# Attention values of the second layer with probabilities as the stationary operand

## The diff under test

"values" now takes blocks of 128 keys x 128 queries of the probabilities as stationary operand, and moves the values, 64 columns of the head and a column of ones behind the high part. y comes out by rows (queries on partitions), with its sum in column 64, in two banks. "norm_y" inverts the sums and multiplies, "turn_y" turns the pair's four blocks back through the ring, and ScalarE copies them to yT. "sums", "rec", "rec_out", "rec_in" and "divide" are gone with their buffers. The first norm of the second layer is put into the end of the first layer's program; the loads of the later weights are issued by SyncE, the casts of identity and masks are done by GpSimd, and w_kvu is split after the turn of the first batch. ORDER1 is a new list with the new steps, starting at another point of the cycle.

```diff
+    steps = steps[:first - 8] + [("snT", 0, 0)] + steps[first - 8:]
+    last = steps.index(("combine", batches - 1, 0))
+    after = steps.index(("combine", batches - 1, 3)) + 1
+    return (steps[:last] + [("first_norm", batches - 1, 0)] + steps[last:after] + [("first_scale", batches - 1, 0)]
+            + steps[after:])
...
+                if name == "first_norm":
+                    dve.wait_ge(early.x_loaded.sem, early.x_loaded.at(0, 16))
+                    for t in range(TB):
+                        nc.vector.bn_stats(early.stats[:, t], early.x_in[:, t]).then_inc(early.stats_ok.sem, 1)
+                    dve.wait_ge(early.stats_ok.sem, early.stats_ok.at(0, TB))
+                    release(dve, dve_passed)
+                    for t in range(TB):
+                        nc.vector.bn_aggr(early.mv[:, t], early.stats[:, t]).then_inc(early.stats_ok.sem, 1)
+                    dve.wait_ge(early.stats_ok.sem, early.stats_ok.at(0, 2 * TB))
+                    nc.vector.tensor_scalar(early.var_eps[:], early.mv[:, :, 1], EPS, None, ALU.add
+                                            ).then_inc(early.stats_ok.sem, 1)
+                if name == "first_scale":
+                    dve.wait_ge(early.rstd_ok.sem, early.rstd_ok.at(0, 1))
+                    nc.vector.scalar_tensor_tensor(out=early.shift[:], in0=early.mv[:, :, 0], scalar=-1.0,
+                                                   in1=early.rstd[:], op0=ALU.mult, op1=ALU.mult
+                                                   ).then_inc(early.stats_ok.sem, 1)
...
-HALVES = ((0, 3), (1, 2))
+VW = HD1 + 1
...
-        ps_out = ctx.enter_context(nc.psum_tensor("l1_ps_out", [P, T], F32))
-        ps_sum = ctx.enter_context(nc.psum_tensor("l1_ps_sum", [P, 2, T // 2], F32))
+        ps_out = ctx.enter_context(nc.psum_tensor("l1_ps_out", [P, 2, TB, P], F32))
...
-        v = sb("v", [P, TB, 2, H * HD1], F16)
+        v_hi = sb("v_hi", [P, TB, H, VW], F16)
+        v_lo = sb("v_lo", [P, TB, H * HD1], F16)
...
-        rec = sb("rec", [P, T // 2])
-        y_rec = sb("y_rec", [P, 2, 2, T // 2])
+        y_rec = sb("y_rec", [P, 2, TB])
+        y_n = sb("y_n", [P, 2, TB, P])
...
+            for parts, sem in zip(late_loads, (up_loaded, down_loaded, out_loaded)):
+                for dst, src in parts:
+                    sp.dma_start(dst, src).then_inc(sem, 16)
...
-                if name == "rec_out":
-                    k = 2 * b + n
-                    sp.wait_ge(rec_ok.sem, rec_ok.at(k, 2))
-                    if k >= 2:
-                        release(sp, sp_passed)
-                        sp.wait_ge(rec_in.sem, rec_in.at(2 * k - 2, 0))
-                    sp.dma_start(rec_dram[k % 2], rec[:]).then_inc(rec_out.sem, 16)
-                if name == "rec_in":
-                    k = 4 * b + n
-                    sp.wait_ge(rec_out.sem, rec_out.at(k // 2, 16))
-                    if k:
-                        release(sp, sp_passed)
-                        sp.wait_ge(y_div.sem, y_div.at(2 * k, 0))
-                    rows = rec_dram[k // 2 % 2].rearrange("(r f j) q -> r f j q", r=2, f=2)
-                    for r in range(2):
-                        sp.dma_start(y_rec[HD1 * r:HD1 * r + HD1],
-                                     rows[r, :, 2 * (n % 2):2 * (n % 2) + 2].partition_broadcast(HD1)
-                                     ).then_inc(rec_in.sem, 16)
...
+            pool.wait_ge(early.loaded, early.all)
+            nc.gpsimd.tensor_copy(ident_h[:], ident[:]).then_inc(cast_ok, 1)
+            nc.gpsimd.tensor_copy(later_h[:], masks[:, 0:2]).then_inc(cast_ok, 1)
+            nc.gpsimd.tensor_copy(mask_h[:], masks[:, 2]).then_inc(cast_ok, 1)
+            pool.wait_ge(cast_ok, 3)
+            for r in range(2):
+                rows = slice(HD1 * r, HD1 * r + HD1)
+                nc.gpsimd.tensor_copy(ident_2[rows], ident[rows, rows]).then_inc(cast_ok, 1)
+            pool.wait_ge(cast_ok, 5)
+            nc.gpsimd.memset(k_b[HD1:P], SHIFT).then_inc(prep_pool, 1)
+            nc.gpsimd.memset(q_b[HD1:P], P_SHIFT).then_inc(prep_pool, 1)
+            pool.wait_ge(prep_pool, 3)
...
-            high_weights(split_in[:4])
+            high_weights(split_in[:3])
...
-                if name == "values":
+                if name == "turn_y":
+                    bank = full(act, f"turn_y{b}_{n}")
                     if b and n % SET == 0:
                         filling(act, f"out{b - 1}_{n // SET}")
                     if not (b or n):
                         act.wait_ge(weights_lo, len(split_in) + len(split_late))
-                    act.wait_ge(pv_done.sem, pv_done.at(PAIRS * b + n, 1))
-                    nc.scalar.activation(yT[:, n], ps_out[:], ACT.Copy, scale=1.0 / V_SCALE).then_inc(y_ok.sem, 1)
+                    nc.scalar.activation(yT[:, n], bank, ACT.Copy, scale=1.0 / V_SCALE).then_inc(drained["act"], 1)
...
+            nc.vector.memset(v_hi[:, :, :, HD1:VW], 1.0).then_inc(prep, 1)
...
-                if name == "xnT" and b == 0:
-                    low_weights(split_in[3:4], 3)
-                    casts()
-                if name == "gate" and b == 0:
-                    low_weights(split_in[4:], 4)
...
+                if name == "xnT" and b == 0:
+                    low_weights(split_in[3:], 3)
...
-                if name == "rec":
-                    k = 2 * b + n
-                    dve.wait_ge(summed.sem, summed.at(PAIRS * b + SET * n + SET, 0))
-                    if k:
-                        dve.wait_ge(rec_out.sem, rec_out.at(k, 0))
-                    for half in range(2):
-                        cols = slice(P * half, P * half + P)
-                        nc.vector.reciprocal(rec[:, cols], ps_sum[:, n, cols]).then_inc(rec_ok.sem, 1)
-                if name == "divide":
+                if name == "norm_y":
                     p = PAIRS * b + n
-                    dve.wait_ge(y_ok.sem, y_ok.at(p, 1))
-                    dve.wait_ge(rec_in.sem, rec_in.at(p // 2, 32))
-                    y = yT[:, n].rearrange("p (c q) -> p c q", q=P)
-                    for f, (c, d) in enumerate(HALVES):
-                        part = y[:, c:d + 1:d - c]
-                        ins = nc.vector.tensor_tensor(part, part, y_rec[:, f, n % 2].rearrange("p (c q) -> p c q", q=P),
-                                                      ALU.mult)
-                    ins.then_inc(y_div.sem, 1)
+                    dve.wait_ge(pv_done.sem, pv_done.at(p, 1))
+                    nc.vector.reciprocal(y_rec[:], ps_out[:, :, :, HD1]).then_inc(rec_ok.sem, 1)
+                    dve.wait_ge(rec_ok.sem, rec_ok.at(p, 1))
+                    if p >= 2:
+                        b_old, n_old = divmod(p - 2, PAIRS)
+                        filling(dve, f"turn_y{b_old}_{n_old}")
+                    nc.vector.tensor_tensor(y_n[:, n % 2].rearrange("p t (r d) -> p r t d", r=2), ps_out[:, :, :, 0:HD1],
+                                            y_rec[:].unsqueeze(3).to_broadcast([P, 2, TB, HD1]), ALU.mult
+                                            ).then_inc(y_ok.sem, 1)
...
-                    pieces = sorted([(k, r, u, c) for u in range(5) for r, k, c in EXP1[u]])
-                    for k in range(TB):
-                        for cv, cp in ((0, 0), (0, 1), (1, 0)):
-                            for _, r, u, c in [x for x in pieces if x[0] == k]:
-                                h = 2 * n + r
-                                ins = pe.matmul(ps_out[HD1 * r:HD1 * r + HD1, k * P:T],
-                                                v[:, k, cv, h * HD1:h * HD1 + HD1],
-                                                probs[:, n % 2, cp, u, c:c + T - k * P],
-                                                start=(k + cv + cp == 0), stop=(k == TB - 1 and cv == 1))
+                    where = {(r, k): (u, c) for u in range(5) for r, k, c in EXP1[u]}
+                    for r in range(2):
+                        h = 2 * n + r
+                        for t in range(TB):
+                            for k in range(t + 1):
+                                u, c = where[r, k]
+                                c += (t - k) * P
+                                hi, lo = [probs[:, n % 2, part, u, c:c + P] for part in range(2)]
+                                pe.matmul(ps_out[:, r, t, 0:VW], hi, v_hi[:, k, h], start=(k == 0), stop=False)
+                                pe.matmul(ps_out[:, r, t, 0:HD1], hi, v_lo[:, k, h * HD1:h * HD1 + HD1],
+                                          start=False, stop=False)
+                                ins = pe.matmul(ps_out[:, r, t, 0:VW], lo, v_hi[:, k, h], start=False, stop=(k == t))
                     ins.then_inc(pv_done.sem, 1)
-                if name == "sums":
-
-                    p, s, j = PAIRS * b + n, n // SET, n % SET
-                    pe.wait_ge(p_lo_ok.sem, p_lo_ok.at(p, 5))
-                    if j == 0 and p >= SET:
```

(94 more changed lines are left out.)

56 lines of the change are left out of this document (32 added, 24 removed).

## The computation

```python
xn = _layernorm(x, axis=-1)
# x + attention(xn) + experts(xn), once per layer; attention of the second layer:
latent_kv = x @ w_kv_down
kv = latent_kv @ w_kv_up                      # 16 heads of 64, keys and values
q = (x @ w_q)
att = jnp.einsum('bqhd,bkhd->bhqk', q, k) * scale
att = jnp.where(causal, att, -jnp.inf)
att = jax.nn.softmax(att, axis=-1)
y = jnp.einsum('bhqk,bkhd->bqhd', att, v)
return y.reshape(Bx, Tx, HD) @ w_out
```

## Where the time went without the edit

| | before |
|---|---|
| time, median of 3 runs | 2899.64 us (2898.55 to 2900.82) |
| profiled execution | 2899.65 us, span 2897.9 us, granted clock 0.991 |
| TensorE busy | 2779.1 us, 96% |
| VectorE busy | 2408.1 us, 83% |
| ScalarE busy | 2077.1 us, 72% |
| GpSimd busy | 1534.6 us, 53% |
| value matmuls (L1706) | x3072, busy 233.1 us |
| broadcast of the reciprocals | x128, 256.0 KB, 4.5 us to landing |

### Its profile

How to read it: one execution, slowest core, us unless ns; L and a number is a source line. 1 busy time by engine, 2 the same in 40 slices (tenths; PEclk the granted TensorE clock), 3 DMA queues, 4 the chain that set the end, 5 groups by cost and what they waited for, 6 DMA issues and landing times.

```text
span 2897.9 us, 71219 instructions
## 1 busy us (share of the span) xinstructions
PE 2779.1 (96%) x27076; PEld 1597.5 (55%) x27076; DVE 2408.1 (83%) x4452; ACT 2077.1 (72%) x4411; POOL 1534.6 (53%) x1355
## 2 busy tenths in 40 slices
PE   5999999999999978999999999999999999999997
PEld 3656665655556544555555555555555555555554
DVE  6888888888878758888888888888888988888886
ACT  3777777777777776777677777777767777777764
POOL 2333333433333344666666666666666666666664
PEclk8999999999999998999999999999999999999999
DMA  4222222222222234445445455454555455454452
GB/s 133 56 59 75 65 67 57 62 63 56 64 74 65 60 100 121 114 112 149 108 122 142 110 127 129 125 126 123 118 134 128 106 135 127 116 136 117 116 146 70
DMA packets 272083, 298.10 MB, mean 103 GB/s; under 512 B 30848, under 2 KB 235648, under 8 KB 271488
## 3 DMA queue, kind: packets, MB, share of 16 engines
q1 hardware_dynamic: 247424, 274.70, 37.9%
q10 hardware_dynamic: 24320, 18.85, 2.0%
HBM read 141.39 MB, written 25.69 MB: 58 GB/s over the span
## 4 chain that ended last, share of the span: by engine, by line
PE 50%; DVE 7%; issue 3%; ACT 1%; POOL 0%; DMA 0%; ACTq 0%; POOLq 0%; SPq 0%; DVEq 0%
PE l_ps_out L1706 8%; PE l_ps_any L1595 6%; PE l_ps_any L1597 5%; PE l_ps_any L1596 5%; PE l_ps_any L1743 5%; PE l_ps_exp L1687 4%; PE l_ps_exp L1689 4%; PE l_ps_any L1752 4%; PE l_ps_any L1662 4%; PE l_ps_sum L1728 3%; PE l_ps_exp L1691 2%; PE l_ps_any L1667 1%; DVE l_q_lo L1423 1%; PE l_ps_any L1589 1%; DVE l_yT L1536 1%
## 5 line engine op out<-in xcount | busy, mean ns | idle before, releaser
L1271 POOL TENSOR_TENSOR stage<-l_p_in,stage 128x512 f16<-128x512 f32 x640 | 758.8, 1197 | 406.5 <-ACT l_p_in L1384 405.5
L1380 ACT ACTIVATE stage<-l_ps_exp 128x512 f16<-128x512 f32 x640 | 389.1, 608 | 158.6 <-PE l_ps_exp L1691 137.7
L696 DVE TENSOR_REDUCE neg_max<-ps_any 128x1 f32<-128x384 f32 (+3 forms) x704 | 407.3, 636 | 100.9 <-PE ps_any L825 96.7
L1280 POOL TENSOR_TENSOR l_hid<-l_hid,l_spread 128x512 f32<-128x512 f32 x256 | 340.6, 1336 | 243.8 <-DVE l_hid L1549 213.1
L469 POOL TENSOR_SCALAR_AFFINE_SELECT probs<-probs 128x512 f32<-128x512 f32 x256 | 162.1, 648 | 463.8 <-ACT probs L556 415.3
L556 ACT ACTIVATE probs<-ps_exp 128x512 f32<-128x512 f32 x640 | 348.2, 601 | 71.0 <-PE ps_exp L840 66.4
L1384 ACT ACTIVATE l_p_in<-l_ps_exp 128x512 f32<-128x512 f32 x640 | 391.8, 612 | 0.0
L1516 DVE TENSOR_REDUCE l_neg_max<-l_ps_any 128x2 f32<-128x768 f32 (+2 forms) x384 | 310.8, 863 | 17.3 <-PE l_ps_any L1667 14.1
L1687 PE MATMUL l_ps_exp<-l_q_a,l_k_a 128*128 128x512 f16 (+3 forms) x1024 | 305.0, 300 | 3.1 <-DMA l_q_b<-l_max_row 1.6
L1689 PE MATMUL l_ps_exp<-l_q_b,l_k_b 66*128 66x512 f16 (+3 forms) x1024 | 295.4, 300 | 0.0
L823 PE MATMUL ps_any<-k_st,q_st 120*128 120x128 f16 (+3 forms) x1024 | 248.1, 305 | 19.3 <-ACT hT L573 6.8
(11 more groups left out here) (262 smaller groups left out, 6670.1 us busy)
## 6 DMA issues: line engine op xcount, KB each, us to landing
l_spread<-route_scratch SPq DMA_DIRECT2D x128, 512.0 KB, 4.9
l_q_a<-l_q_hi SPq DMA_DIRECT2D x256, 128.0 KB, 2.4
l_y_rec<-rec_scratch SPq DMA_DIRECT2D x128, 256.0 KB, 4.5
l_q_b<-l_q_lo SPq DMA_DIRECT2D x128, 128.0 KB, 2.4
l_k_a<-l_k_hi SPq DMA_DIRECT2D x128, 128.0 KB, 2.7
l_k_a<-l_k_lo SPq DMA_DIRECT2D x128, 128.0 KB, 2.8
l_k_b<-l_k_hi SPq DMA_DIRECT2D x128, 128.0 KB, 2.6
q_st<-rot_hi SPq DMA_DIRECT2D x64, 128.0 KB
```

Source lines behind the costliest of these rows:

```text
L696: nc.vector.tensor_reduce(neg_max[:, n % 2, heads[0]:heads[0] + k, t], src, AX.X, ALU.max, negate=True).then_inc(drained["dve"], 1)
L1271: nc.gpsimd.tensor_tensor(probs[:, n % 2, 1, u], p_in[:, m % P_SLOTS], probs[:, n % 2, 0, u], ALU.subtract).then_inc(p_lo_ok.sem, 1)
L1280: nc.gpsimd.tensor_tensor(at, at, spread[:, c % 3, n % SPREAD], ALU.mult).then_inc(weighted.sem, 1)
L1380: nc.scalar.activation(probs[:, n % 2, 0, u], bank, ACT.Exp, scale=float(HD1) ** -0.5).then_inc(exp_done.sem, 1)
```

## Timing with the edit

New time over old: 0.9775, so faster.

The changed kernel takes 2834.85 us (median of four, 2833.74 to 2835.03) against 2899.41 us before: a ratio of 0.9775 with a 95% interval of 0.9760 to 0.9789, 64.6 us less. The prediction said 2881 us, 2862 to 2912 us: the right direction, less than a third of the size, and the measured time lies outside the range.

What follows compares the result with a forecast made beforehand. The prediction took TensorE to bound the kernel where the change acts. From 2899.6 us it subtracted 5 us for the head pairs, 6 us at the handover and 8 us at the end: 2880.6 us, range 2862 to 2912 us.

Steps and rivals of the forecast that it cites:

- TensorE bounds the kernel where the change acts.: Second layer: TensorE is 90% busy or more, at a granted clock of 0.9 or more in nearly all slices.
- 60 matmuls at 0.030 us, turns 0.53 us, 0.08 us less per pair.: One head pair on TensorE: 1.80 us of value matmuls plus 0.53 us of turns, 2.33 us against 2.41 us before.
- The feared 0.040 us per matmul: Value matmuls, if probability blocks do not load behind them: 0.6 us more per pair, 77 us in all, about 2958 us.
- I halve that for waits in the ring, which gets eight more banks to fill: -5 us.: Second layer's head pairs: 10 us less over 128 pairs, halved for waits in the ring with eight more banks per batch.
- VectorE is not the bound in the middle; worth nothing by itself.: Middle: VectorE loses two multiplies and its share of a long reciprocal, counted as no gain by itself.
- Handover -6 us.: Between the layers: 2.65 us of casts leave VectorE's chain, first norm and five DMA issues leave the start; 6 us less.
- End -8 us.: Kernel's end: reciprocals skip memory, removing a 4.47 us broadcast and the one before, against about 2 us added; 8 us less.

## Review

### Why the prediction had the direction and missed the size

**Main cause.** 32 of the 64.7 us by which the span shrank are in the middle of the second layer, where the new form and its step list together cut the batch period from 111.1 to 108.6 us. Over 13 batches there TensorE was busy 109.4 us per batch before and 107.8 us after, and idle 1.7 and 0.8 us: 1.6 us less busy, 0.9 us less idle. How much is the form's and how much the list's, no run separates. An estimate: the form is 0.15 us less work per pair from start to start, 1.2 us per batch, and where a known amount of TensorE's work was taken out, about 0.64 of it became time (2.2 us removed gave 1.4 us in the kernel before, 2.3 us removed gave 1.5 us in the changed one). That makes 0.8 us the form's, 1.2 us at most, and leaves 1.3 to 1.7 us to the list. That the list is needed is measured: the new form in the list of before takes 2973.3 us, with a period of 117.1 us (2964.7 us and 116.4 us with the turns of y placed later), and the changed kernel with only its turns of y moved forward takes 2930.4 us, with 115.0 us. The rest of the 64.7 us: 15.5 us at the end, 11.6 us in the handover and the first two batches, 5.4 us in the first layer.

**"TensorE bounds the kernel where the change acts."** Right for most of it, TensorE is busy 98 to 99% in the middle. But busy 98% did not make its work worth its full size. When work was taken out, waits for VectorE's maxima appeared or grew (from none to 3.9 us in the kernel before, from 5.4 to 9.6 us in the changed one, over 1480 us); VectorE is busy 87% there before and 86% after.

**"60 matmuls at 0.030 us, turns 0.53 us, 0.08 us less per pair."** The mechanism held. From start to start it is 0.029 to 0.030 us, 1.80 us for the 60; the loads of the blocks of probabilities add nothing to that. The turn read in the changed kernel costs 0.46 us; others take 0.43 to 0.50 us in front of products with 128 stationary rows and 0.53 to 0.57 us in front of the scores with 64. The 0.53 us of the forecast was read in front of the column sums. So about 0.15 us less per pair, twice the forecast of 0.08 us. The feared 0.040 us per matmul did not come.

**"I halve that for waits in the ring, which gets eight more banks to fill: -5 us." This is the step that failed.** It took the new list for neutral and added a loss, on work that was itself put at half its size. The middle gave 32 us. TensorE's waits between 1220 and 2700 us fell from 22 to 11 us, although the ring has more to do: a wait of about 1.1 us in nearly every batch, for a bank that VectorE had not emptied, is gone, and those that are left are short, most of them 0.4 us or less and none above 0.9 us. The fear was sound for a list that is not made for the form: with the list of before that one wait was gone too, but others rose, and TensorE's idle time was 94 us instead of 24 us in the same 1480 us. The change contained both parts, and what its list would do to the waits was not estimated at all.

**"VectorE is not the bound in the middle; worth nothing by itself."** Not tested by itself. Nearly all waits of TensorE in the middle, before and after, end at an instruction of VectorE. Its work fell by 66 us over the span (2408.1 to 2341.8 us), in the middle from 96.8 to 93.1 us per batch. No run takes VectorE's work away alone, so its part in the 2.5 us is not separated.

**"Handover -6 us."** The handover and the first two batches gave 11.6 us. With the handover's edits alone undone this stretch took 7.0 us more, the trace from the first layer's end 5.9 us more, and the time was 2.6 us longer in the median. So the forecast is near for the edits. The rest of the 11.6 us lies in the same stretch and is left to form and list; that is not shown by a run. TensorE waited 7 us less for the first turned input (8.9 to 1.9 us).

**"End -8 us."** Right in kind, a little small: behind the last low part of a probability come 16.0 us instead of 26.0 us. Two broadcasts through memory of 4.9 and 4.5 us went. TensorE stood idle 11.7 us of this end before and 4.4 us after, and its granted clock there was 0.89 and 1.00. The other 5.5 us lie ahead of that point, between the turn of the last batch's input and the last low part (160.0 us before, 154.5 us after).

**Not in the prediction: the first layer, -5.4 us.** Its instructions are the same but for the first norm at its end. Before, TensorE waited 6.0 us in twelve places for the transfers of k, after 0.8 us in two. Moving only the second layer's five small norm buffers ahead of the first layer's buffers gave 4.3 us of the time (2895.0 against 2899.3 us). Yet the kernel before without half of its column sums, with first layer and buffers as before, also showed a first layer of 1069.9 us instead of 1074.8 us, and it still waited 4.9 us in twelve places for k. How much of the 5.4 us is the change's, and whether these waits are the cause, stays open.

Whether the new list would help the old form was not tried. In it the output product of a batch's later four pairs comes after values of the next batch's later pairs, and in the old form these values' copy writes the buffer which that product reads.

### What to carry to other kernels

A change of form and its step list are one change: price the form on the bound engine, then look in the trace of before for the waits that its list leaves, since a new list may remove them, and the old one may not carry the new form at all. Where an engine is 98% busy in a fixed order of steps, take out a known amount of its work once and see what share becomes time; here it was about 0.64 by the distances of starts. Where a step needs two other engines first, such as norm and then turn, try its distance from its source together with the rest of the list: an early turn cost 6.4 us per batch in the new list, a late one brought back only 0.8 us per batch in the list of before.

### What the runs showed of the hardware

At a granted clock of 1.00, matmuls with a new 128x128 stationary block each start 0.029 to 0.030 us apart with 64 or 65 moving columns, in runs of 60, though each load's own record is 97 to 98 ns long. Those with 128 moving columns and a new block start about 0.055 us apart:

```profile
2002.85 0.22 PE L1679 MATMUL l_ps_exp<-l_q_a,l_k_a 128*128 128x128 f16 x1
2002.90 0.22 PE L1681 MATMUL l_ps_exp<-l_q_b,l_k_b 66*128 66x128 f16 x1
2002.96 0.22 PE L1683 MATMUL l_ps_exp<-l_mask_h,l_ident_h 128*128 128x128 bf16 x1
```

The Trainium skill, page "TensorE: Matmul & The Clock Gate", section "Back-to-back issue gap", gives for a single matmul a gap of N/2.4 + 2.5 ns, an estimate of 29.6 ns for 65 columns; the trace agrees. For a stream of loads and matmuls the same section gives about 81 ns at 128 columns; here it is about 55 ns with a new block each time, and the measurement decides.
